# Layer 0's 3x3 convolution by four half-width products, and half of the up projection moved behind the join

## The chip, the cores and the metric

One core of a Trainium2 chip runs the whole program. It has five engines with an instruction queue each: TensorE (PE; its weight loads are listed apart as PEld), VectorE (DVE), ScalarE (ACT), GpSimd (POOL) and SyncE (SP), which here only issues DMA. They are ordered by semaphores. The metric is the device time of one execution in microseconds (us). The profile is one profiled execution; its times count from the first instruction.

## The reference, cut to what matters

A batch of 16 images of 192 channels and 32x32 pixels goes through four layers. The change is in layer 0, whose core is this (shortened):

```
seq = x.reshape(b, c, h*w).transpose(0, 2, 1)
h = layernorm(seq);  x_in, z = split(h @ w_up + b_up, 2)        # 384 + 384 channels
x_act = silu(causal filter of 4 taps over x_in);  q, k = x_act @ w_q, x_act @ w_k;  v = x_in
hs = mlstm_scan(q, k, v, input gate, forget gate)               # 12 heads of 32
hn = per-head norm of hs
x1 = seq + ((hn + skip * x_act) * silu(z)) @ w_down + b_down
x2 = silu(seq @ w_lin + b_lin)
y = conv2d(x1 + x2, conv2_w, 3x3, pad 1) + conv2_b
y = leaky_relu(batch_norm over the 16 images(y))
```

Before this `seq` is a group norm of x. All of it is float32, and so is the kernel but for a few gate broadcasts in bfloat16. Layers 1 to 3 (an attention layer, a deformable convolution, a gated convolution) follow, and are not changed.

## The kernel before, in words

Layer 0 works image by image. Channels lie on partitions: 192 channels are a tile of 128 and a rest of 64, and the rest of the image's upper 16 rows lies on partitions 0 to 63, that of its lower 16 rows on 64 to 127. PSUM is eight banks of 512 float32 columns. `Banks.take` and `Banks.hold` deal them out in turn; whoever gets a bank waits first for the one who last emptied it. `hold` keeps a bank out of the turn until `drop`.

The order of each engine's queue is written out by hand in `stages` (L1349). Each part of the work is a Python generator for each engine, and a `yield` is a step; `weave` takes steps of several generators in proportion. All engines run the same sequence of steps, so that "after step 16 of the scan" is a place in each queue. For image b the sequence is:

- the first 5 of 18 steps of `conv(b - 1)`, the convolution of the image before;
- `project(b)`: the gates, q and k (L935), with 2 convolution steps ahead of the broadcast of the gates (L943, L949);
- `scan(b)`: 24 steps (8 chunks of 128 positions by 3 groups of 4 heads), woven with the last 11 convolution steps, and from step 8 on with `ahead(b + 1)`, the group norm and the layer norm of the next image. In a step PE makes scores s (L1053), for which DVE lays out q on a diagonal (L1087) and which DVE multiplies by the decay (L1100), and PE adds the products with v (L1018, L1023). A chunk begins with transposes of k and v (L1041, L1046; DVE and ACT empty them, L1106 and L1125), and ends with the state's update (PE L1032, DVE L1073, L1079);
- `norm(b)`: a chain on DVE and ACT (L1151 to L1177) over the scan's output `osb`, woven with `enter(b + 1)`, the six blocks of the next image's up projection on PE (L706, L709), the first three for x_in, the last three for z, which ACT empties (L778, L781: SiLU);
- `join(b)`: PE multiplies by w_lin (L1213 to L1219), ACT takes its SiLU into `sl` (L1277), DVE adds (L1250); PE transposes the normed output (L1227), DVE adds the skip and multiplies by the gate (L1256, L1258), PE multiplies by w_down (L1238, L1240), DVE adds (L1265) and writes the padded images `ypa` and `ypb`; in between DVE runs the causal filter of the next image (L739, L743), and ACT copies two halo rows (L1279, L1280).

The convolution (L1288 to L1321) takes nine taps. For the 128 upper output channels a step is one tap: two products over the 128 channels (L1299, 512 columns each) and two over the 64 rest channels (L1301), which run side by side on two halves of the array's rows, nine steps in all. The 64 last output channels take nine more steps, where the two halves of the image run side by side on the array's column halves (L1313), and the rest channels on both (L1315). The upper part holds two banks, the last one holds one. ACT adds the bias into `yo` (L1327), DVE takes statistics (L1335), SP stores (L1341, L1345). `yo`, `sl` and `lnr` are one buffer; therefore `act_join` waits for the stores and statistics of image b - 1 before it writes `sl` (L1273 to L1275).

## Time and profile before

| | us |
|---|---|
| median of 3 runs | 8928.08 |
| lowest and highest run | 8906.81, 8931.55 |
| the profiled execution's own time | 8917.17 |
| its span, first to last instruction | 8915.4 |
| layer 0, of it | to about 3391 |

The page gives for each engine its busy time and share of the span, then the span in 40 slices with the busy tenths of each, the clock granted to TensorE in tenths, and DMA. The chain of waits is the work that ended last, followed back. The timeline lists instructions in order; an idle time ahead of one stands in square brackets with what ended it. A float32 product is recorded as two instructions. The page's slices of layer 0 are the first 15.

### The profile page before, as it was taken

To read this page: it belongs to the slowest core of one execution; us is meant where nothing else is said; L and a number is where in the kernel's file an instruction comes from. 1 tells how busy PE (TensorE), PEld (TensorE's weight loads), DVE (VectorE), ACT (ScalarE), POOL (GpSimd) and SP (SyncE) were. 2 spreads that over 40 slices of the span, in tenths; PEclk is the share of its full clock that TensorE was granted. 3 is DMA by queue.
4 is the path that set the end of the run, shared out by engine and by line. 5 is a ranking of instruction groups with operands and counts; after the bars stand their busy time and mean duration, and the time that the engine had idled before them with its cause. 6 is when DMAs were issued, how large, how long until landed. Compare 5 with 4: busy or idle time off the path is not lost.

```text
span 8915.4 us, 92950 instructions
## 1 busy us (share of the span) xinstructions
PE 7633.1 (86%) x34478; PEld 3414.6 (38%) x34478; DVE 5788.5 (65%) x10165; ACT 3557.1 (40%) x6596; POOL 1926.9 (22%) x1640
## 2 busy tenths in 40 slices
PE   7999999999999985668888888888888888888867
PEld 4444444444444441123333333333333333333333
DVE  5666666666666663357667667766766766766774
ACT  3343333334434332433543543443444354354330
POOL 1111111111111110012322321431341232132152
PEclk9999999999999996668889888888989888888988
DMA  1111111111111112024444543544544444354375
GB/s 63 36 36 36 36 36 41 36 39 44 46 42 40 36 34 71 4 75 119 151 130 116 165 140 105 157 150 110 156 152 126 117 156 137 104 163 142 101 222 141
DMA packets 244195, 849.57 MB, mean 95 GB/s; under 512 B 46412, under 2 KB 49176, under 8 KB 243360
## 3 DMA queue, kind: packets, MB, share of 16 engines
q1 hardware_dynamic: 150272, 388.71, 16.2%
q0 software_dynamic: 92160, 453.06, 16.0%
q8 instruction: 274, 4.49, 0.2%
q10 hardware_dynamic: 1312, 1.87, 0.1%
q14 instruction: 177, 1.45, 0.1%
HBM read 602.10 MB, written 89.68 MB: 78 GB/s over the span
## 4 chain that ended last, share of the span: by engine, by line
PE 62%; DVE 22%; ACT 8%; DMA 3%; issue 3%; SPq 1%; POOL 1%; ACTq 0%; DVEq 0%; POOLq 0%
PE ps L2106 10%; PE ps L2566 5%; DVE arena L1818 4%; PE ps L2351 4%; PE ps L1053 4%; PE ps L1299 3%; PE ps L1023 3%; PE ps L2116 3%; PE ps L935 3%; PE ps L2577 2%; PE ps L2547 2%; PE ps L2237 2%; PE ps L1301 2%; PE ps L1313 2%; PE ps L2044 2%
## 5 line engine op out<-in xcount | busy, mean ns | idle before, releaser
L2384 POOL DMA_INDIRECT arena<-img,arena x1152 | 1365.9, 1186 | 2723.7 <-DMA img<-arena 1845.5
L2281 DVE SCALAR_TENSOR_TENSOR arena<-arena 128x384 f32<-128x384 f32 x1152 | 749.6, 651 | 641.7 <-DMA arena<-img,arena 638.0
L1818 DVE TENSOR_REDUCE arena<-ps 128x2 f32<-128x1024 f32 x768 | 894.2, 1216 | 337.1 <-PE ps L2085 334.3
L967 POOL TENSOR_TENSOR arena<-arena 128x512 f32<-128x512 f32 x384 | 437.1, 1143 | 2778.4 <-DMA arena<-decay 2778.4
L1959 ACT ACTIVATE arena<-ps 128x512 f32<-128x512 f32 x1536 | 818.0, 603 | 347.3 <-PE ps L2116 344.8
L2566 PE MATMUL ps<-arena 128*64 128x512 f32 x3072 | 833.4, 669 | 129.3 <-DMA arena<-arena 73.1
L2106 PE MATMUL ps<-arena 128*64 128x512 f32 x3072 | 937.9, 713 | 0.0
L2351 PE MATMUL ps<-arena 128*96 128x128 f32 x4608 | 616.7, 291 | 52.2 <-DVE arena L2270 52.0
L2351 PEld LDWEIGHTS ps<-arena 128*96 128x96 f32 x4608 | 563.3, 175 | 230.6 <-issue 230.2
L1053 PE MATMUL ps<-arena 128*128 128x512 f32 x768 | 446.8, 666 | 86.1 <-DVE arena L1073 46.6
L935 PE MATMUL ps<-arena 128*128 128x512 f32 x1152 | 507.2, 597 | 0.0
L1100 DVE TENSOR_TENSOR arena<-ps,arena 128x512 f32<-128x512 f32 x384 | 265.4, 691 | 334.1 <-PE ps L1053 296.8
L2287 DVE SCALAR_TENSOR_TENSOR arena<-arena 128x192 f32<-128x192 f32 x1152 | 480.6, 418 | 0.0
L2116 PE MATMUL ps<-arena 32*128 32x512 bf16 x1536 | 358.9, 440 | 139.4 <-ACT arena L1959 81.5
L1132 ACT ACTIVATE arena<-arena 128x128 f32<-128x128 f32 x1536 | 476.4, 389 | 0.4
L2085 PE MATMUL ps<-arena 32*128 32x512 bf16 x1536 | 284.9, 416 | 167.5 <-DVE arena L1818 143.0
L1087 DVE COPY arena<-arena 32x128 f32<-32x128 f32 x1536 | 403.6, 263 | 16.8
L2566 PEld LDWEIGHTS ps<-arena 128*64 128x64 f32 x3072 | 208.5, 147 | 522.7 <-issue 462.5
L1023 PE MATMUL ps<-arena 128*128 128x33 f32 x3072 | 392.0, 273 | 0.1
L1023 PEld LDWEIGHTS ps<-arena 128*128 128x128 f32 x3072 | 391.9, 199 | 0.3 <-DVE arena L1100 0.3
L1923 ACT ACTIVATE arena<-arena 96x1024 bf16<-96x1024 f32 x96 | 97.7, 1052 | 696.4 <-DVE arena L1828 696.4
L2116 PEld LDWEIGHTS ps<-arena 32*128 32x128 bf16 x1536 | 74.5, 94 | 745.1 <-ACT arena L1959 640.8
(336 smaller groups left out, 11667.9 us busy)
## 6 DMA issues: line engine op xcount, KB each, us to landing
arena<-arena SPq DMA_DIRECT2D x1024, 144.5 KB, 2.9
arena<-decay SPq DMA_DIRECT2D x384, 256.0 KB, 3.2
img<-arena SPq DMA_DIRECT2D x162, 384.0 KB, 2.6
arena<-img,arena POOLq DMA_INDIRECT x1152, 4.5
arena<-y SPq DMA_DIRECT2D x16, 768.0 KB, 6.4
arena<-x SPq DMA_DIRECT2D x16, 768.0 KB, 6.3
...
```

The lines of the kernel that those rows point to most:

```text
L935: i = pe.matmul(ps[:, :], w[:, c, 128 * m:128 * m + 128], xa[:, c, H(h)], start=c == 0, stop=c == 2)
L1023: i = pe.matmul(po[:, 33 * h:33 * h + 33], px[:, 128 * j:128 * j + 128], v1[:, 33 * h:33 * h + 33], start=False, stop=j == 3)
L1053: pe.matmul(ps[:, :], kk[:, g, sl], self.qd[n % 3].rearrange("p a b -> p (a b)"), start=True, stop=True).then_inc(*S.mark("s_pe", b, n))
L1818: dve.tensor_reduce(out, self.wides[B.at("max", b, g, n, h) // 2].rearrange("p (a b) -> p a b", a=2), AX.X, AL.max).then_inc(*S.mark("max_ ...
L1959: act.activation(self.p[n % 6], B("score", b, n)[:, :], ACT.Exp).then_inc(*S.mark("p_act", b, n))
L2106: pe.matmul(o[64 * m:64 * m + 64, :], self.va[:, tb, 64 * hd:64 * hd + 64], self.p[n % 6], start=tb == 0, stop=tb == 7).then_inc(*S.mark(" ...
L2116: pe.matmul(ps[:, :], ks[r, hd // 3, 128 * tb:128 * tb + 128], qs[r, hd // 3, H(h)], start=True, stop=True).then_inc(*S.mark("score_pe", b ...
L2281: dve.scalar_tensor_tensor(gb[:, 0:384], gb[:, 384:768], pp[:, 1, n:n + 1], gb[:, 0:384], AL.mult, AL.add).then_inc(*S.mark("corner_x", b, n))
L2287: dve.scalar_tensor_tensor(self.tk[n // 9 % 2][:, n % 9, :], gb[:, 192:384], pp[:, 0, n:n + 1], gb[:, 0:192], AL.mult, AL.add).then_inc(*S ...
L2351: i = pe.matmul(ps[0:96, 128 * k:128 * k + 128], tk[:, tap, 96 * k:96 * k + 96], C["ID"], start=tap == 0, stop=tap == 8)
L2384: pool.indirect_dma_start(self.g[n % 6], None, img, bass.IndirectOffsetOnAxis(ap=ii[:, n:n + 1], axis=0)).then_inc(*S.landed(f"{self.tag}g ...
L2566: i = pe.matmul(ps[64 * t:64 * t + 64, :], self.dg[J % 2][:, o:o + 2, :].rearrange("p a b -> p (a b)"), win, start=n == 0, stop=n == 2)
```

## The change

- The convolution goes by four products for two neighbouring columns: from the padded image four part images are made of columns 0 to 3 of each overlapping group (0 - 2, 1 + 2, 2 - 1, 3 - 1), of 16 columns a row; each is multiplied by its own filter; products 0 + 1 + 2 give the even column and 1 - 2 + 3 the odd one. Products 0 and 3 share one bank's halves with 1 and 2 such that DVE adds them.
- `ypa`, `ypb` become `ya` (34x34) and `yb` (50x34, the rest channels of both halves on all partitions), which lie over `osb`. POOL clears both in each image, behind the norm's reciprocal (`pool_norm`), and makes the part images in the join (`pool_join`): `va` over the gate buffer `zs` of the image that the join has finished, `vb` for the rest channels. ACT's two halo copies grow from 32 to 512 columns.
- PE's 18 steps: three blocks n (upper channels of image half 0, of half 1, last channels of both), three filter rows, two pairs of products. Each block holds two banks.
- ACT empties 256 columns with the bias into `p1`; DVE adds it to the first bank, adds and subtracts the fourth quarter, and then takes the statistics: three more DVE operations a block. The stores wait for DVE.
- `sl`/`yo` gets a buffer of its own, `lnr` shares `sq1`.
- `stages`: the z half of `enter(b)` goes from the norm to behind the join, ahead of the convolution; the 18 steps fall 4, 2, 9 in the scan, 3 in the norm (before 5, 2, 11, 0).
- Once, at the start, DVE makes the combined filters (eight operations). The arena grows by 700 columns; one digit pair of `PACE` (the pacing of layers 1 to 3 in image 1) changes from 24 to 31.

```
-    def pe_enter(self, pe, b):
+    def pe_enter(self, pe, b, part):
...
-        for m in range(6):
+        for m in range(3 * part, 3 * part + 3):
...
+    def pool_norm(self, pool, b):
+        yield from skip(7)
+        pool.wait_ge(*self.S("norm_dve", b, "inv"))
+        pool.memset(self.ya, 0.0)
+        pool.memset(self.yb, 0.0).then_inc(*self.S.mark("zero", "pad", b))
+        yield
+    def pool_join(self, pool, b):
+        S, ya, yb, va, vb = self.S, self.ya, self.yb, self.va[b % 2], self.vb
+        parts = ((0, 2, AL.subtract), (1, 2, AL.add), (2, 1, AL.subtract), (3, 1, AL.subtract))
+        pool.wait_ge(*S("zero", "pad", b))
+        for key, r0, r1 in (("upper", 0, 17), ("last", 0, 34), ("lower", 17, 34)):
+            if key == "last":
+                pool.wait_ge(*S("conv_pe", b - 1, 2))
+                pool.wait_ge(*S("halo", b, 1))
+                for n, q in enumerate((0, 3, 1, 2)):
...
+                    t = pool.tensor_tensor(vb[r, n % 2], y[:, :, i:i + 31:2], y[:, :, j:j + 31:2], op)
+            else:
+                pool.wait_ge(*S("join_dve", b, "y", 0 if key == "upper" else 2))
...
+                for q, (i, j, op) in enumerate(parts):
+                    t = pool.tensor_tensor(va[:, q, r0:r1, :], ya[:, r0:r1, i:i + 31:2], ya[:, r0:r1, j:j + 31:2], op)
+            t.then_inc(*S.mark("parts", b, key))
     def pe_conv(self, pe, b):
...
+        pe.wait_ge(*S("prep0", "u", 1, 3))
+        pe.wait_ge(*S("parts", b, "lower"))
+        for n in range(3):
+            banks = []
+            for q, by in enumerate(("first", "y")):
+                ps, free = B.hold(("conv", b, n, q), ("conv_dve", b, n, by))
+                pe.wait_ge(*free)
+                banks.append(ps)
+            out = [banks[q in (1, 2)][:, 256 * (q in (2, 3)):256 * (q in (2, 3)) + 256] for q in range(4)]
+            m = slice(128, 192) if n == 2 else slice(0, 128)
+            halves = list(enumerate(both)) if n == 2 else [(n, slice(0, 128))]
+            for y in range(3):
+                for n2, pair in enumerate(((0, 1), (3, 2))):
+                    rows = lambda h: slice(16 * h + y, 16 * h + y + 16)
+                    for q in pair:
+                        for h, r in halves:
+                            pe.matmul(out[q][r, :], part(0, y, q, m), flat(va[:, q, rows(h), :]), start=y == 0 and n2 == 0, stop=False)
+                    for t, q in zip(both, pair):
+                        for h, r in halves:
+                            i = pe.matmul(out[q][r, :], part(1, y, q, m)[t], flat(vb[t, n2, rows(h), :]), start=False, stop=y == 2 and n2 == 1)
+                    if y == 2 and n2:
+                        i.then_inc(*S.mark("conv_pe", b, n))
+                    yield
+            for q in range(2):
+                B.drop(("conv", b, n, q))
     def act_conv(self, act, b):
...
+            yield from skip(6)
+            act.wait_ge(*S("conv_pe", b, n))
+            act.wait_ge(*S("conv_dve", b if n else b - 1, n - 1 if n else 2))
+            act.activation(self.p1, self.B("conv", b, n, 1)[:, 0:256], ACT.Identity, bias=self.W["C2B"][:, n // 2:n // 2 + 1]).then_inc(*S.mark("conv_act", b, n))
+    def dve_conv(self, dve, b):
...
+            yield from skip(6)
...
+            dve.tensor_tensor(y, one.rearrange("p (s n) -> p s n", s=2), self.p1.unsqueeze(1).to_broadcast([128, 2, 256]), AL.add).then_inc(*S.mark("conv_dve", b, n, "first"))
+            dve.wait_ge(*S("conv_dve", b, n, "first"))
+            dve.tensor_tensor(y[:, 0, :], y[:, 0, :], two[:, 256:512], AL.add)
+            dve.tensor_tensor(y[:, 1, :], y[:, 1, :], two[:, 256:512], AL.subtract).then_inc(*S.mark("conv_dve", b, n, "y"))
+            dve.wait_ge(*S("conv_dve", b, n, "y"))
             dve.bn_stats(self.stats[:, n, b, :], self.yo[:, n, :]).then_inc(*S.mark("conv_dve", b, n))
     def sp_conv(self, sp, b):
...
+        yield from skip(6)
+        sp.wait_ge(*S("conv_dve", b, 2, "y"))
...
-        run(enter(0))
+        run(enter(0, 0))
         for b in range(NB):
             g = conv(b - 1) if b else iter(())
-            run(some(g, 5))
+            run(enter(b, 1))
+            run(some(g, 4))
...
-            weave((scan(b), 24), (g, 11))
+            weave((scan(b), 24), (some(g, 9), 9))
             if b + 1 < NB:
-                weave((norm(b), 8), (enter(b + 1), 6))
+                weave((norm(b), 8), (g, 3), (enter(b + 1, 0), 3))
             else:
-                run(norm(b))
+                weave((norm(b), 8), (g, 3))
             join(b)
```

## Rows read from the trace of the kernel before

**Rows 1.** The page: busy times, and PE's busy tenths in 40 slices.

```profile
PE 7633.1 (86%) x34478; PEld 3414.6 (38%) x34478; DVE 5788.5 (65%) x10165; ACT 3557.1 (40%) x6596; POOL 1926.9 (22%) x1640
...
PE   7999999999999985668888888888888888888867
```

**Rows 2.** Stretches of one image: length, busy PE, PEld, DVE, ACT, POOL, clock, DMA.

```profile
2007.00:2037.30 30.30, 30.30 (x177) 19.18 (x177) 26.89 (x68) 14.59 (x44) 8.82 (x8) 1.00 0.40 113
2037.30:2095.10 57.80, 53.13 (x270) 31.31 (x269) 36.71 (x105) 23.24 (x66) 12.17 (x11) 0.94 0.13 42
2095.10:2119.10 24.00, 22.96 (x66) 7.27 (x65) 20.34 (x16) 17.56 (x23) 0.00 (x0) 1.00 0.05 12
2119.10:2136.20 17.10, 13.96 (x60) 6.27 (x60) 16.57 (x24) 2.11 (x4) 0.00 (x0) 1.00 0.00 0
```

**Rows 3.** The chain of waits through norm and join: start, us, what.

```profile
2108.12 3.36 DVE arena L1167
...
2115.80 3.36 DVE arena L1177
2119.16 1.99 DVE arena L1250 x3
2121.15 0.67 DVE arena L1256
```

**Rows 4.** The timeline of PE in the same image: start, us, instruction, [idle before].

```profile
2033.27 1.08 PE L1313 MATMUL ps<-arena 128*64 128x512 f32 x4
2034.28 1.08 PE L1315 MATMUL ps<-arena 64*64 64x512 f32 x4
2035.29 1.12 PE L1053 MATMUL ps<-arena 128*128 128x512 f32 x2
...
2082.75 1.49 PE L1053 MATMUL ps<-arena 128*128 128x512 f32 x2 [3.19 <-DVE arena L1073]
...
2095.16 1.97 PE L706 MATMUL ps<-arena 128*128 128x512 f32 x4
...
2113.00 1.99 PE L1213 MATMUL ps<-arena 128*128 128x512 f32 x4
...
2136.23 1.98 PE L1299 MATMUL ps<-arena 128*128 128x512 f32 x4 [1.14 <-DVE arena L1265]
2138.14 1.13 PE L1301 MATMUL ps<-arena 64*128 64x512 f32 x4
2139.20 1.99 PE L1299 MATMUL ps<-arena 128*128 128x512 f32 x4
...
2198.69 1.32 PE L1053 MATMUL ps<-arena 128*128 128x512 f32 x2 [1.93 <-DVE arena L1087]
2199.80 3.40 PE L1299 MATMUL ps<-arena 128*128 128x512 f32 x4
```

**Rows 5.** PE in the last image's join, where nothing is woven into the norm.

```profile
3328.86 4.67 PE L1227 MATMUL ps<-arena 128*128 128x128 f32 x24 [14.54 <-DVE arena L1177]
3335.11 2.81 PE L1240 MATMUL ps<-arena 128*128 128x512 f32 x6 [1.57 <-DVE arena L1258]
```

**Rows 6.** Groups of DVE and ACT instructions: busy us, mean ns of one, idle before.

```profile
L1100 DVE TENSOR_TENSOR arena<-ps,arena 128x512 f32<-128x512 f32 x384 | 265.4, 691 | 334.1 <-PE ps L1053 296.8 <-issue 31.5
L1106 DVE TENSOR_TENSOR arena<-ps,arena 128x384 f32<-128x384 f32 x128 | 70.0, 547 | 0.0
L115 ACT ACT_TABLE_LOAD x65 | 83.4, 1283 | 104.4 <-PE ps L501 51.7 <-DVE arena L798 43.3 <-DVE arena L2702 6.9
```

**Rows 7.** From issue to landing of the y stores of L1345.

```profile
DMA to landing us min/median/max: 2.2/2.4/3.6
```

**Rows 8.** POOL's mask and DVE's diagonal copy: duration ns min/median/max.

```profile
L967 POOL TENSOR_TENSOR arena<-arena x384: 1084/1091/2075, 120.3 to 3298.5; 128x512 f32<-128x512 f32 x192
L1087 DVE COPY arena<-arena x1536: 150/218/1156, 137.6 to 3303.9; 32x128 f32<-32x128 f32 x192
```

134 lines of the change are left out of this document (59 added, 75 removed).

## The prediction

> **What bounds the kernel now.** I read the page first: PE is busy in 86% of the span, DVE in 65%, and in layer 0 (the first 15 slices) PE stands at nine tenths [rows 1]. So PE looks like the bound. Then I cut one image of layer 0 (period 205 us) into its stretches [rows 2]. In the first scan stretch (chunks 1 to 3) PE is busy in all of 30.3 us, but DVE already in 26.9. In the rest of the scan PE has 53.1 of 57.8 us, DVE 36.7, at a mean granted clock of 0.94. In the norm PE is nearly full (23.0 of 24.0), yet what sets its end is another engine: the chain of waits goes from one DVE reduction to the next (2108.12, 2115.80) and on through the join's DVE operations [rows 3]. In the join DVE is busy 16.6 of 17.1 us. So PE work taken away counts in convolution, project and scan; in norm and join, 41 us of the 205, it doesn't, and anything added to DVE or ahead of it does. These are the two scales on which I weigh the change.
>
> **The convolution on PE.** A full tap step is 2136.23 to 2138.14 = 1.91 us for two K=128 products (a float32 product is two passes, so four) and 1.06 up to 2139.20 for the two side by side (two passes long), 2.97 us [rows 4]. The two passes of difference are 0.85, so a pass of 512 columns is 0.43 us, one of 256 columns 0.215, and each group pays 0.2 more, for the change of tile shape. A step of the last block is 1.01 + 1.01 = 2.02 [rows 4], 0.15 a change. Before: 9 x 2.97 + 9 x 2.02 = 44.9 us. After, blocks 0 and 1 have 12 steps of 4 x 0.215 + 0.2 + 2 x 0.215 + 0.2 = 1.69; block 2 has 6 of 4 x 0.215 + 0.15 + 2 x 0.215 + 0.15 = 1.59, if the four 64x64 quarters run side by side (if only two do, 2.02, that is 2.6 us more an image). Sum 29.8: 15.1 us less PE work an image. By place: in front 4 steps, 6.8 (before 5, 14.9); ahead of the gates' broadcast 3.4 (5.9, so -2.6); in the scan 6 x 1.69 + 3 x 1.59 = 14.9 (2 x 2.97 + 9 x 2.02 = 24.1, so -9.2); in the norm 4.8 (0).
>
> **Front.** In front of project stand now three blocks of the up projection and four steps: a block is (2113.00 - 2095.16)/6 = 2.97 [rows 4], so 8.9 + 6.8 = 15.7 against 14.9 + 1.14 of wait for y. -0.3, if the part images are ready 8.9 us after the last w_down product.
>
> **POOL's part images.** They are not in the trace as such; POOL's nearest operation is the mask, 512 elements in 1.09 us [rows 8], 2.13 ns an element. "upper" and "lower" are four operations of 272, 2.4 us each, "last" four of 544, 4.7 us. The last can start after the second y and two halo copies of 512 columns (0.63 each, an estimate from the 0.69 of a 512-column DVE operation [rows 6]). From the second y: 1.3 + 4.7 + 2.4 = 8.4, while PE has its third w_down product (2.8, [rows 5]) and 8.9 us, 11.7 in all. 3.3 us of slack at the best. But this work reads SBUF at the same time as DVE's filter. [Rows 8]: the diagonal copy takes 0.218 us in the median and 1.156 at most, about one mask operation more. So DVE waits out a POOL operation: first the two filter operations ahead of the second y, then those ahead of the third. Serialised, the 2.1 us of filter ahead of the second y and up to 4.7 us behind it use the slack up. I take +1.0 us of PE waiting for "lower" (bounds 0 and 4; 4 is all of "last" in series less the slack).
>
> A rule of the Trainium skill bears on this: "SBUF — State Buffer", section "SBUF: two separate sides", has DVE and GpSimd share a port pair by an exclusive lock, also where a DVE operation has two SBUF inputs and GpSimd reads SBUF. The filter's scalar_tensor_tensor has two. By the rule every overlap is in series, which is the upper bound of 4 us; by the median copy of [rows 8], most operations are not hit. The same skill's "GPSIMD Engine Reference", section "Performance pitfalls for Q7 kernels", has reads with a step above 8 bytes cost half as much again; the parts read every second float, 8 bytes. No row here shows a strided POOL operation.
>
> **The join: where I expect the gain to go.** In `stages` the third block's DVE part runs when the convolution's generator is asked for the 19th time. `weave` does that after the norm's last step, so behind L1177 in DVE's queue. Call L1177's end T (2119.16 before). DVE then does: add 512 columns from PSUM 0.69; two of 256 columns, 0.40 each by the line through 691 and 547 ns for 512 and 384 columns [rows 6]; so y stands at T + 1.5, statistics behind it. Three things hang on that:
> - The banks. Following the turn of the eight banks, the w_lin products of image b get the banks that the third block gave back, which wait for "first" and "y" of that evacuation (in most images both, at times only "first"). So L1213 to L1219, which before ran in the norm's cover (2113.00), now start at T + 1.5. PE has then been idle since its third x_in block (2095.16 + 3 x (1.59 + 2.97) = 2108.8), some 11 us. After a gap of 14.54 us, 24 transposes took 4.67 us [rows 5], for 2.8 where the gap was 1.15: a clock at the 1.2 GHz level for the first microseconds, 1.9 us lost. The four halves of `lin` take 4.0 us + 1.9, SiLU's first input comes after 3.0 + 1.9: T + 6.4.
> - The store. SP issues two DMAs at T + 1.5, 0.55 apart; landing takes 2.4 [rows 7]: T + 4.5. `act_join` waits for it, but `lin` is later.
> - The table. Before, SiLU's table was loaded already for z; now ACT comes from Exp/Ln and loads it behind these waits: 1.28 us [rows 6].
> So SiLU 1 ends at T + 6.4 + 1.3 + 0.7 = 8.4, SiLU 3 (which the second DVE add needs) 1.3 later, two adds of 0.7 each: the first skip at T + 11.1, where before it was at T + 2.0 [rows 3]. The norm itself ends 0.2 earlier. Join: +8.9 us for each of 15 images. Lower bound 7.0 (full clock all along), upper 10.5 (low clock also in the w_down products, which again have a gap ahead).
>
> **The scan.** PE's 9.2 us are not all span. (a) The first step's convolution now needs the bank of the k transpose, so it waits for DVE's score product and L1106 (0.7 + 0.55 after s); in the trace it started without that wait, but at half clock, 3.40 us for 1.98 [rows 4]. Its saving of 1.3 is gone, and the low clock lasts longer: +1.3 + 0.9. (b) Chunks 1 to 3: PE work 30.3 - 2.9 = 27.4, DVE 26.9 less 1.3 of statistics = 25.6. Two engines that hand work to each other at 93% don't run at 100%: +1.2 (bounds 0 and 2.5). (c) Two banks are held to the scan's end, before one: the transposes and scores of later chunks now wait for L1073 or L1106 one place earlier, four chunks x 0.3: +1.3. (d) Block 1's evacuation behind step 16 puts 1.5 us on DVE in the layer norm's chain: +0.8; the convolution step now ahead of L681 fills a gap: -0.8. Sum -9.2 + 4.7 = -4.5 (bounds -8.5 and -2). The gap of 3.19 ahead of step 21 and the low clock behind it [rows 4] stay.
>
> **Sum.** An image: +8.9 + 1.0 - 0.3 - 2.6 - 4.5 = +2.5; times 15: +37. Once: the filters at the start, eight operations of 576 elements, 0.76 and less each: +5.9, on the way to the first layer norm. At the end the last convolution: -15.1, the part images uncovered +5.6, low clock +1.9, evacuation +1.4: -6.2. POOL's clears lie in the norm, while DVE waits for ACT. Layers 1 to 3: 0. Total +37 on the profiled execution's 8917 (span 8915): 8954. The median of the runs is 11 above that execution, so the median after: 8928 + 37 = 8965.
>
> **Rivals.**
> - A, the scan gives PE's gain back in full and the join costs less: DVE keeps pace as it does in the trace's second scan stretch (36.7 of 57.8 busy, [rows 2]). -8.5 in the scan, join +7.0, POOL 0: -4.4 an image, -66 in all: 8862. Decided by whether PE's wait at the join stays under 11.4 us (8.5 + 2.6 + 0.3). Chance 0.22 for this and anything faster; within it 0.03 that the join's waits are covered altogether (-15 x 15 = -225: 8700), against which speaks that DVE is queued in order.
> - B, gain and loss cancel: scan -6.5, join +8.9, POOL 0: -0.5 an image: 8921 to 8950. Chance 0.22.
> - C, the part images are late, the lock being paid in full: +4 for +1.0, and the quarters run two by two (+1.5 of it on the span): +7 an image: 9033. Against it, the slack of 3.3. Chance 0.16.
> - The forecast: 0.40, with a range of its own of 8935 to 9000. With A and C the range is 8870 to 9050. 0.3% of the time, 27 us, is what a measurement of this kernel can tell from none. Faster by more: A and 0.02 of B, 0.24; within: the rest of B and the forecast's lower end, 0.26; slower: 0.50.
>
> **What would show it.** After the norm's last DVE operation: three operations of the convolution, then an idle DVE of some 7 us; L1213's successor with an idle of 10 us or more, ended by DVE; a table load ahead of the join's SiLU (if it starts before T + 3, the join term is wrong). The scan about 98 us long for 102.6; a step of block 0 at 1.69, of block 2 at 1.59 (2.02 if quarters go in twos). PE waiting for POOL ahead of the convolution: none for A, 1 us for the forecast, 4 for C. Wrong altogether if the period falls by 5 us or more, or rises by 7.

## The result: slower by 1.9%, more than four times the forecast's loss and outside its range

The changed kernel takes 9084.43 us (median of 8 runs, 9060.79 to 9098.14), the kernel before 8916.80 beside it (8 runs). The ratio is 1.0189, with a 95% interval of 1.0169 to 1.0208. Forecast were 8965 and a range of 8870 to 9050: the direction holds, the size does not. The loss is 168 us beside the kernel before, where 37 was forecast.

The profiled execution of the changed kernel has a span of 9080.7 us, against 8915.4 before: +165.3. Cut at two events, the norm's last DVE operation of the first image and of the last one, it comes to:

| stretch | before | after | difference | forecast |
|---|---|---|---|---|
| start, to the first image's norm | 258.3 | 264.6 | +6.3 | +5.9 |
| 15 periods of images | 3070.5 | 3283.3 | +212.8 | |
| last norm to the end of layer 0 | 63.7 | 66.5 | +2.8 | |
| layers 1 to 3 | 5522.8 | 5466.2 | -56.6 | 0 |

The last image's join and conv lie in the third row, which the forecast had as join +8.9 and end -6.2, +2.7 together. The first row proves nothing: from the start to the first image's norm the seven traces of the kernel before and of those made from it take 257.1 to 265.9 us, and the twelve of the changed one and of those made from it 255.1 to 270.9, so a difference of 6 us is within what single executions differ by. So two things are off, with opposite signs: the images cost far more than forecast, and layers 1 to 3 got shorter, which nobody had asked of them. The two errors hide each other in part.

The image, in medians over ten of them (images 4 to 13), by the same events on both traces:

| stretch of an image | before | after | difference | forecast |
|---|---|---|---|---|
| norm's end to the first skip | 1.9 | 10.8 | +8.9 | +8.9 |
| first skip to the gates' product (L912, now L928) | 30.0 | 33.4 | +3.4 | +0.7 (front -0.3, POOL +1.0) |
| gates to the scan's first s | 47.6 | 45.05 | -2.5 | -2.6 |
| scan | 103.0 | 108.8 | +5.8 | -4.5 |
| end of the scan to the norm's end | 23.3 | 23.65 | +0.35 | -0.2, inside the join's term |
| period | 205.9 | 221.7 | +15.8 | +2.5 |

The page's first part and two of its rows in 40 slices, for the changed kernel (engine, busy us, share, instructions):

```profile
PE 7508.4 (83%) x35246; PEld 3535.1 (39%) x35246; DVE 5921.9 (65%) x10317; ACT 3521.3 (39%) x6566; POOL 2224.4 (24%) x1862
...
PE   7888888888888887467888888888888888888877
...
PEclk8998888898888888568989998889888888989888
```

PE's busy time fell by 125 us only [rows 1], though the 15 us of products that the change takes from an image would be 240 over sixteen images; in layer 0 it now stands at eight tenths, where it stood at nine. The third row is the clock that was granted: eight tenths in most of layer 0, where the page of before has nine throughout. The work went, and idle time and a lower clock took its place.

The stretches of one image of the changed kernel (columns as in rows 2: length, busy time of PE, PEld, DVE, ACT, POOL, granted clock, DMA). They are join to first skip, front, project, and the scan in two parts:

```profile
2025.60:2036.40 10.80, 9.28 (x40) 4.48 (x40) 4.19 (x9) 3.13 (x4) 0.00 (x0) 0.77 0.11 24
2036.40:2069.70 33.30, 28.31 (x95) 11.31 (x93) 22.33 (x24) 7.89 (x11) 16.59 (x13) 0.95 0.00 0
2069.70:2114.80 45.10, 41.56 (x134) 18.70 (x132) 22.24 (x35) 20.44 (x31) 5.22 (x4) 0.97 0.08 25
2114.80:2176.50 61.70, 57.66 (x340) 41.51 (x340) 52.43 (x147) 24.63 (x78) 17.54 (x16) 0.94 0.27 82
2176.50:2223.10 46.60, 37.17 (x170) 21.77 (x164) 22.57 (x58) 15.33 (x41) 4.36 (x4) 0.78 0.12 34
```

The last line is the one to look at. In the scan's last part PE is busy in 37.2 of 46.6 us at a granted clock of 0.78; before, the last 57.8 us (a longer part, chunks 4 to 7) had 53.1 at 0.94 [rows 2]. Cut by the starts of the scores (L1053, now L1069), in medians over ten images:

| part of the scan | before | after |
|---|---|---|
| chunk 0 | 13.8 | 14.3 |
| chunks 1 to 3 | 30.4 | 29.4 |
| chunks 4 and 5 | 27.6 | 29.8 |
| chunk 6 | 17.1 | 22.1 |
| chunk 7, to the last copy of the output | 13.7 | 12.9 |

The scan's growth lies in chunks 4 to 6, and most of it in chunk 6.

What happens there is in PE's timeline of the changed kernel (start, us, instruction; idle ahead of it and what ended it in brackets):

```profile
2185.86 0.55 PE L1057 MATMUL ps<-arena 128*128 128x128 f32 x3 [2.92 <-DVE arena L1089]
2186.24 0.49 PE L1062 MATMUL ps<-arena 128*128 128x128 f32 x3
2188.22 2.08 PE L1069 MATMUL ps<-arena 128*128 128x512 f32 x2 [1.49 <-DVE arena L735]
...
2192.21 1.98 PE L1355 MATMUL ps<-arena 128*64 128x256 f32 x8
2194.11 1.13 PE L1358 MATMUL ps<-arena 64*64 64x256 f32 x8
...
2209.80 0.90 PE L1062 MATMUL ps<-arena 128*128 128x128 f32 x3 [3.98 <-DVE arena L1089]
```

L1057 and L1062 are the transposes of a chunk's k and v (`kt` and `v1` in the code); each needs a bank, and the bank in turn still holds a state that DVE copies out at L1089 (before: L1073). Before, PE came to its v transpose at this point with 0.4 us to wait and had one long wait, of 3.2 us, in the whole part [rows 4]. Now it waits 2.9, 1.5 and 4.0. And the conv step between two waits, 1.60 us at full clock, takes 1.98 + 1.13 less their overlap, 2.97. The clock of these stretches, with the same columns as above:

```profile
2187.60:2197.80 10.20, 9.58 (x31) 4.97 (x32) 3.44 (x7) 3.40 (x8) 2.18 (x2) 0.50 0.08 26
2197.90:2208.00 10.10, 7.92 (x39) 4.57 (x37) 5.88 (x13) 4.97 (x12) 1.09 (x1) 1.00 0.11 28
2208.10:2218.30 10.20, 8.50 (x32) 5.00 (x33) 5.21 (x18) 4.48 (x14) 0.00 (x0) 0.50 0.00 0
```

A granted clock of 0.50 is the 1.2 GHz level, of 1.00 the 2.4 GHz one. An image has 48.1 us at the lower level on average, where it had 12.3. The scan's share of it is 28.5 us in the median, before 12.0, and PE does in them what it would do in half the time. The images of the changed kernel differ among themselves in the same way: with the same code, a scan of 105.6 us has 22.8 us at half clock, and one of 112.5 has 38.7.

### The profile page after: what moved, and what is told of

The parts are those of the page before. It is cut to its first block, busy times and chain, and to the rows that moved or that the text cites. A ratio compares the mean times of both kernels' runs of the same rounds, so it can differ in the third digit from the quotient of the medians.

```text
span 9080.7 us, 94896 instructions
## 1 busy us (share of the span) xinstructions
PE 7508.4 (83%) x35246; PEld 3535.1 (39%) x35246; DVE 5921.9 (65%) x10317; ACT 3521.3 (39%) x6566; POOL 2224.4 (24%) x1862
## 3 DMA queue, kind: packets, MB, share of 16 engines
q1 hardware_dynamic: 150272, 388.71, 15.8%
q0 software_dynamic: 92160, 453.06, 15.8%
## 4 chain that ended last, share of the span: by engine, by line
PE 58%; DVE 23%; ACT 9%; issue 4%; DMA 3%; POOL 3%; SPq 1%; ACTq 0%; DVEq 0%; POOLq 0%
PE ps L2157 10%; PE ps L2617 5%; DVE arena L1869 4%; PE ps L1069 4%; PE ps L2402 4%; PE ps L1355 3%; PE ps L2167 3%; PE ps L1039 3%; PE ps L951 3%; PE ps L2628 2%; PE ps L2598 2%; PE ps L1358 2%; PE ps L2288 2%; DMA arena<-img,arena 1%; PE ps L2095 1%
## 5 line engine op out<-in xcount | busy, mean ns | idle before, releaser
L2157 PE MATMUL ps<-arena 128*64 128x512 f32 x3072 | 935.9, 712 | 0.0
L2617 PE MATMUL ps<-arena 128*64 128x512 f32 x3072 | 813.6, 656 | 131.7 <-DMA arena<-arena 73.3
L1069 PE MATMUL ps<-arena 128*128 128x512 f32 x768 | 485.8, 719 | 89.3 <-DVE arena L1103 42.0
L951 PE MATMUL ps<-arena 128*128 128x512 f32 x1152 | 507.2, 596 | 0.0
L1103 DVE COPY arena<-arena 32x128 f32<-32x128 f32 x1536 | 422.7, 275 | 16.8
L1355 PE MATMUL ps<-arena 128*64 128x256 f32 (+1 forms) x1536 | 371.8, 454 | 63.5 <-POOL arena L1323 39.3
L2637 POOL TENSOR_TENSOR arena<-arena 128x768 f32<-128x768 f32 x64 | 95.6, 1506 | 1194.3 <-PE ps L2617 1193.9
```

The lines of the kernel that those rows point to most:

```text
L951: i = pe.matmul(ps[:, :], w[:, c, 128 * m:128 * m + 128], xa[:, c, H(h)], start=c == 0, stop=c == 2)
L1069: pe.matmul(ps[:, :], kk[:, g, sl], self.qd[n % 3].rearrange("p a b -> p (a b)"), start=True, stop=True).then_inc(*S.mark("s_pe", b, n))
L1355: pe.matmul(out[q][r, :], part(0, y, q, m), flat(va[:, q, rows(h), :]), start=y == 0 and n2 == 0, stop=False)
L2157: pe.matmul(o[64 * m:64 * m + 64, :], self.va[:, tb, 64 * hd:64 * hd + 64], self.p[n % 6], start=tb == 0, stop=tb == 7).then_inc(*S.mark(" ...
L2617: i = pe.matmul(ps[64 * t:64 * t + 64, :], self.dg[J % 2][:, o:o + 2, :].rearrange("p a b -> p (a b)"), win, start=n == 0, stop=n == 2)
```

## The experiments

Each kernel ran beside the kernel before on the same chip; the ratio is to that one. Stage times are medians over ten images, as in the table above.

### The join: e1_scan12

The changed kernel with all late conv steps in the scan, so that the third block's evacuation stands ahead of the norm.

```diff
-            weave((scan(b), 24), (some(g, 9), 9))
+            weave((scan(b), 24), (g, 12))
             if b + 1 < NB:
-                weave((norm(b), 8), (g, 3), (enter(b + 1, 0), 3))
+                weave((norm(b), 8), (enter(b + 1, 0), 3))
```

> The changed kernel with 12 convolution steps woven into the scan and none into the norm, so that the third block's evacuation stands ahead of the norm in DVE's queue and the w_lin products have their banks during the norm. Theory (queue order costs the join 8.8 us an image): SiLU's input is there long before the norm ends, the first skip operation comes 2 to 3.5 us after L1193 and not 10.7; the three steps (4.8 us of PE work) go into the scan and fill part of its gaps: 6 to 8 us less an image, 8970 to 8995 in all. Rival 1 (the scan is bound by DVE and banks, its PE gaps take the three steps for nothing): 8.5 to 9 us less, 8950. Rival 2 (the join's wait is the half clock after the norm's idle PE, not the order of the queues): first skip still 8 us or more behind L1193, 9084.

Measured: 8993.64 us, ratio 1.0089 (1.0063 to 1.0116). From the norm's end to the first skip it is 1.91 us again, as before. The period falls from 221.7 to 214.9 only: the three steps and the evacuation now lie in the scan, which goes to 111.1. So the join's +8.9 hangs on the place of the third block (e1 moves its three PE steps together with its evacuation; the wait that goes is the one for DVE's L1383, below); what it leaves is a scan that is 8 us longer than before's for 4.4 us less conv work in it (six steps of 1.69 and six of 1.59 for 24.1 us).

How the chain runs in the changed kernel's join is seen in DVE's and in ACT's timeline:

```profile
2025.55 0.68 DVE L1380 TENSOR_TENSOR arena<-ps,arena 128x512 f32<-128x512 f32 x1
2026.26 0.42 DVE L1382 TENSOR_TENSOR arena<-arena,ps 128x256 f32<-128x256 f32 x1
2026.60 0.41 DVE L1383 TENSOR_TENSOR arena<-arena,ps 128x256 f32<-128x256 f32 x1
2027.05 0.70 DVE L1385 BATCH_NORM_STATS2 arena<-arena 128x6 f32<-128x512 f32 x1
2033.88 0.75 DVE L1266 SCALAR_TENSOR_TENSOR arena<-arena 128x512 f32<-128x512 f32 x1 [6.13 <-ACT arena L1291]
...
2031.86 1.28 ACT L115 ACT_TABLE_LOAD   x1 [12.54 <-PE ps L1231]
2033.16 1.84 ACT L1291 ACTIVATE arena<-ps,arena 128x512 f32<-128x512 f32 x3
```

DVE ends the norm at 2025.6, empties the third block by 2027.0, and then idles 6.1 us for SiLU, which waits for the table and w_lin's product. That product waited 11.9 us for DVE's L1383, as PE's waits over layer 0 show (us in total, times, longest):

```profile
PE ps L1229 <- DVE arena L1383: 167.0, 14, 11.9
PE ps L1062 <- DVE arena L1089: 54.7, 14, 4.0
...
PE ps L1057 <- DVE arena L1089: 41.0, 14, 2.9
PE ps L1355 <- POOL arena L1323: 39.3, 15, 6.5
...
PE ps L1355 <- DVE arena L1122: 20.1, 15, 1.3
```

### The order of the z half alone: e2_zhalf and e3_products

e2 is the kernel before with the z half of the up projection behind the join; e3 the changed kernel with it back in the norm.

```diff
e2, on the kernel before:
+            run(enter(b, 1))
             run(some(g, 5))
...
-                weave((norm(b), 8), (enter(b + 1), 6))
+                weave((norm(b), 8), (enter(b + 1, 0), 3))
e3, on the changed kernel:
+        run(enter(0, 1))
...
-            run(enter(b, 1))
...
-                weave((norm(b), 8), (g, 3), (enter(b + 1, 0), 3))
+                weave((norm(b), 8), (g, 3), (chain(enter(b + 1, 0), enter(b + 1, 1)), 6))
```

> The kernel before with one part of the change alone: the z half of the up projection behind the join, ahead of the nine-tap convolution. Theory (norm and join are bound by DVE, so that PE work taken out of the norm is not given back): the 8.9 us of PE work land on the path in full, less the 1.1 us wait for y: +7.8 us an image, about 9035 against 8917 before. Rival (PE at half clock after an idle stretch in the norm slows the join as well): +9.5 us or more, over 9060. Rival 2 (PE still bounds the norm): +0 to +3, under 8965.

> The changed kernel with the z half back in the norm (4, 2, 9, 3 convolution steps as in the changed kernel). Theory (the convolution's start is set by POOL's part images, so that the z half behind the join is free): PE waits some 11 us ahead of the convolution instead of working 8.9 and waiting 2.3; the same time, 9065 to 9110 (1.3 us an image less where SiLU's table is loaded before the join, up to 1.7 more where a longer wait lowers the clock). Rival (POOL is early, the z half costs its 8.9 us): 8 us an image less, 8965.

Measured: e2 9014.83 us, ratio 1.0118 (1.0097 to 1.0140), period +6.4: the front grows by 7.5 us, and 1.5 come back in the norm, which the theory did not have. e3 9117.95, ratio 1.0225 (1.0206 to 1.0245), with the same median period as the changed kernel (221.9 and 221.7); the total is 8 us over the theory's range, and no run says why. PE's waits in e3 say why:

```profile
PE ps L1355 <- POOL arena L1323: 166.7, 15, 11.2
PE ps L1229 <- DVE arena L1383: 83.7, 14, 6.0
```

Without the z half in front of it the convolution waits 11.1 us an image for POOL's part images. So the move costs some 6 us by itself, because it puts work where the front has no idle PE, and the four products need it all the same: it is the cover of POOL.

### POOL's part images: e4_noparts

The changed kernel with 9 of POOL's 12 operations an image left out (three are still made).

```diff
-                for n, q in enumerate((0, 3, 1, 2)):
+                for n, q in ((2, 1), (3, 2)):
...
-                for q, (i, j, op) in enumerate(parts):
+                for q, (i, j, op) in ((3, parts[3]),):
```

> The changed kernel with 9 of POOL's 12 part image operations in the join left out (the convolution reads stale data there; all waits stay). Theory (POOL's chain behind the second y costs 2.3 us of PE wait and 1.5 us of half clock in the first step): 3.6 us an image less, 9025 to 9035. Rival 1 (the forecast's size): 1 us an image, 9069. Rival 2 (the lock between POOL and DVE's filter also delays the third y and the filter's end): 5 us or more an image, under 9010.

Measured: 9004.10 us, ratio 1.0102 (1.0073 to 1.0132). From first skip to gates it takes 29.5 us for 33.4, so POOL's term is +3.9 (forecast 1.0, upper bound 4). The scan falls by 2.6 too, where nothing of POOL's parts lies; it has less half clock (24.8 us for 28.5). With that the median is under 9010, in rival 2's range, though the front shows theory 1's size. In e3 as well, which leaves the scan's code alone, the scan is 106.1 us, 2.7 under the changed kernel's: a difference of this size in the scan can come from what lies outside it.

The durations of POOL's two kinds in the changed kernel, ns min/median/max, first and last start, form:

```profile
L1323 POOL TENSOR_TENSOR arena<-arena x128: 627/648/1637, 276.1 to 3578.4; 128x272 f32<-128x272 f32 x128
...
L1317 POOL TENSOR_TENSOR arena<-arena x64: 1085/2008/2095, 280.9 to 3575.4; 64x544 f32<-64x544 f32 x64
```

By itself an operation costs what was forecast: 0.63 us for 272 elements and 1.09 for 544 (forecast 0.6 and 1.17, from the mask [rows 8]). The median of L1317 is 2.01. And DVE's filter beside it:

```profile
2046.13 1.56 DVE L758 SCALAR_TENSOR_TENSOR arena<-arena 128x1024 f32<-128x1024 f32 x1
2047.67 0.69 DVE L1279 TENSOR_TENSOR arena<-ps,arena 128x512 f32<-128x512 f32 x1
2048.28 3.17 DVE L758 SCALAR_TENSOR_TENSOR arena<-arena 128x1024 f32<-128x1024 f32 x2
...
2053.02 6.09 DVE L758 SCALAR_TENSOR_TENSOR arena<-arena 128x1024 f32<-128x1024 f32 x3
```

POOL's part images in the same stretch:

```profile
2050.34 7.69 POOL L1317 TENSOR_TENSOR arena<-arena 64x544 f32<-64x544 f32 x4
2058.17 3.25 POOL L1323 TENSOR_TENSOR arena<-arena 128x272 f32<-128x272 f32 x4
```

In the kernel before each of these filter operations takes 1.27 to 1.29 us, all 144 of them. Here five of them (the lines of 3.17 and 6.09 us) take 9.26, 1.85 each, while POOL's take nearly twice their own time. The ends alternate: DVE's three last filter operations end at 2055.0, 2057.1 and 2059.1, POOL's L1317 between them at 2056.0 and 2058.0. So each of the two waits for the other in turn, and an operation of either kind takes 2.0 us there. The front pays 3.9 for it, next to the upper bound of 4.

The Trainium skill's "SBUF — State Buffer", section "SBUF: two separate sides", has the two engines exclude each other on a shared port, and by that rule every overlap is in series; the trace agrees, with the alternating ends and 2.01 us for 1.09; one of each kind in full series would be 1.09 + 1.28 = 2.37 us, so some 0.3 of it still overlaps. The same skill's "GPSIMD Engine Reference", section "Performance pitfalls for Q7 kernels", puts its penalty on steps above 8 bytes only; these read with a step of 8, and the trace agrees with no penalty (0.63 us for 272 elements, 2.3 ns each, for the mask's 2.1).

### DVE's evacuation: e5_tinyevac

```diff
-            dve.tensor_tensor(y, one.rearrange("p (s n) -> p s n", s=2), ...
+            dve.tensor_tensor(y[:, :, 0:2], ...[:, :, 0:2], ...
-            dve.tensor_tensor(y[:, 0, :], y[:, 0, :], two[:, 256:512], AL.add)
-            dve.tensor_tensor(y[:, 1, :], y[:, 1, :], two[:, 256:512], AL.subtract)
+            dve.tensor_tensor(y[:, 1, 0:2], y[:, 1, 0:2], two[:, 256:258], AL.subtract)
```

> The changed kernel with VectorE's three adds behind each block of the convolution cut to two of their columns (two instructions of 4 columns and one of 2 in place of 0.68 + 0.35 + 0.46 us per block; the output is not the reference's). It asks how much of the scan's 108.8 us (before: 103.1; forecast 98) is VectorE's added work between its own steps of the chain. Theory 1 (what failed in the scan is PE's lost cover, its held banks and the half clock; the evacuation is small): the adds save 1.5 us of VectorE per block, two blocks lie in the scan, and the chain is VectorE's only in part, so the scan falls by 0 to 1.5 us, the period by 0.5 to 2.5 with the block that lies in front of the join's wait, and the median comes to 9045 to 9075. Rival (VectorE's work sets the scan's pace, and the chain pays each of its microseconds and the clock that falls behind it): scan at or below 105.5, period 4 or more less, median under 9025.

Measured: 9055.05 us, ratio 1.0155 (1.0138 to 1.0172); scan 106.4 (-2.4), join -0.7, period -2.9. The median is in theory 1's range, and the scan's share lies between the two: more than the 1.5 that theory 1 allowed it, less than the rival's 3.3. But e3 and e4 have 2.7 and 2.6 us less in the scan with its code untouched, so this run doesn't show that the evacuation costs the scan 2.4 us: it bounds it. The three operations are 1.5 us per block on DVE, and the scan pays at most 2.4 for two blocks. The forecast had +0.8.

### The places of the conv steps: e6_place

```diff
+        def placed(b, g, at):
+            s = scan(b)
+            for n in range(24):
+                next(s)
+                for _ in range(at.count(n)):
+                    next(g, None)
+            run(s)
...
-            weave((scan(b), 24), (some(g, 9), 9))
+            placed(b, g, (0, 2, 5, 8, 11, 14, 17, 20, 22))
```

> The changed kernel with its nine conv steps of the scan put behind the scan's steps 0, 2, 5, 8, 11, 14, 17, 20 and 22 instead of 0, 2, 5, 8, 10, 13, 16, 18 and 21: the three late ones go to where PE waits for the copies of the state (behind step 17 in front of kt(6) it waited 2.92 us, in front of the last v1 3.98). Nothing else changes; the number of steps and of products is the same. Theory 1 (the saved conv work left the chain of the state uncovered, and the gaps pull the clock down): the wait in front of kt(6) falls from 2.9 to about 1, the scan from 108.8 to 104 to 107 us, median 9000 to 9060. Rival (the chain behind the state is VectorE's and the order of PE's filling doesn't move it: gaps come up elsewhere of the same sum): scan within 1 us of 108.8, median 9065 to 9105.

Measured: 8999.90 us, ratio 1.0087 (1.0070 to 1.0104). The scan takes 102.2 us: -6.6, more than theory 1 gave it, for the place of five of the nine steps. The median of the whole is at the theory's lower end. The wait for the state's bank is still there, but in front of the convolution's new block, with the same 2.9 us; the one that goes is half of the last:

```profile
PE ps L1355 <- DVE arena L1089: 41.0, 14, 2.9
...
PE ps L1057 <- DVE arena L735: 28.5, 14, 2.8
...
PE ps L1062 <- DVE arena L1089: 26.8, 14, 2.3
```

In means over the 14 images after the first, the scan is 5.6 us shorter than the changed kernel's (103.1 for 108.7). PE's idle time in it falls by 1.6 us only (12.9 to 11.3), its time at half clock by 9.2 (29.6 to 20.4), which gives at most 4.6 more. So most of what the places bring is clock again, and not waiting.

### Products of zeros where PE waits: e7_filler

```diff
+        def filler(b):
+            if b:
+                for _ in range(14):
+                    pe.matmul(B("conv", b - 1, 2, 0)[:, 0:100], W2, self.zz, start=False, stop=False)
...
+            if c == 6:
+                filler(b)
             ps, free = B.take(("kt", b, c), ("kt_dve", b, c))
...
+            if c == 7:
+                filler(b)
             ps, free = B.take(("v1", b, c), ("v1_act", b, c))
```

> The changed kernel with 14 products of 100 columns of zeros (added into an accumulation that is open, so the sum stays) on PE in front of kt(6) and again in front of the last v1 of images 1 to 15: the two places where PE idles 2.9 and 4.0 us in the scan and behind which its granted clock stood at half for 10.2 us (from 2187.6 and 2208.1 on in the image read). They carry nothing; each set costs PE about 14 x 0.1 us at most at full rate 1.2 to 1.6 us. Theory 1 (of the scan's +5.8 us over before the half clock is the larger part, and the idle PE brings it): the two stretches at half clock go or get shorter (48.1 us of half clock per image to 30 or less), the scan falls by 2 to 5 us although PE does more, median 9005 to 9055. Rival (the half clock only stretches what waits for VectorE anyway, and the order of the work is the bound): the clock comes back but the scan stays within 1 us or grows by up to 3, median 9070 to 9130.

Measured: 9005.69 us, ratio 1.0091 (1.0073 to 1.0109). The scan takes 100.6 us, 8.2 less than the changed kernel's and 2.4 less than before's, although PE does 6.6 us of work more; the join takes 0.9 us of it back. The image's second line is free of half clock to the end:

```profile
2055.70:2066.00 10.30, 8.06 (x18) 4.03 (x18) 7.26 (x20) 3.37 (x12) 1.09 (x1) 0.50 0.08 27
2066.10:2157.50 91.40, 85.48 (x546) 61.97 (x547) 68.03 (x187) 37.66 (x110) 20.80 (x19) 1.00 0.23 70
```

This is the experiment that decides. Nothing in the order, the banks or DVE's work was touched; PE was only kept busy in two waits. The scan comes to within some 2 us of the 98.5 that the forecast's -4.5 would give. A set of 14 takes PE about 3.3 us, twice what was expected of it. The half clock was not a thing that stretched idle time: it was on the chain.

The Trainium skill's "TensorE: Matmul & The Clock Gate", section "HAM oscillation — how this bites in real kernels", describes bursts of matmuls parted by waits, each of which starts at the low clock again. The trace agrees: waits of 2.9 and 4.0 us with 10.2 us at 0.50 at each of them, and none once they are filled.

### One bank more: e8_heldbank

The kernel before, with one more bank held through its last block.

```diff
+        _, free = B.hold(("conv", b, 3), ("conv_act", b, 2))
+        pe.wait_ge(*free)
         for tap in range(9):
...
+        B.drop(("conv", b, 3))
```

> The kernel before with one bank of PSUM more held by the convolution through its last block (taken with a wait when the last block begins, given back when it ends), otherwise unchanged. The changed kernel holds two banks per block for one; the forecast put this at +1.3 us per image. Theory 1 (a bank less for the scan's short tiles costs a wait of PE now and then): period 0.5 to 2.5 us over before's 205.9, median 8925 to 8955. Rival 1 (the banks are the hidden cost of the changed scan: +5.8 where -4.5 was forecast): period +4 or more, median over 8975. Rival 2 (no cost at all, the rotation has room): within 0.3% of before, 8890 to 8943, ratio's interval over 1.

Measured: 9019.37 us, ratio 1.0104 (1.0087 to 1.0122). The period grows by 9.1, all of it in the scan (112.2): rival 1. PE's waits in this kernel, and the one that answers in the kernel before:

```profile
PE ps L1046 <- DVE arena L1073: 45.0, 14, 4.0
...
PE ps L1053 <- DVE arena L720: 20.8, 14, 1.5
```

```profile
PE ps L1046 <- DVE arena L1073: 6.1, 14, 0.4
```

The same places wait as in the changed kernel, though nothing of the four products is in it. In the medians of the images PE idles 2.1 us more in the scan (7.0 for 4.9) and has 12.9 us more at half clock (24.9 for 12.0). Half of 12.9 is 6.5; with the 2.1 it makes 8.6 of the 9.1. By this sum one bank costs some 2 us of waiting, and the clock behind it three times as much. It is shown on the kernel before; no run gives the changed kernel its bank back, so how much of the changed scan's 5.8 us the two banks make stays open.

### Put together: e10_together, e11_filled, e12_beforefill

e10 takes e1's order, a placement of the twelve steps, and two small waits. e11 adds e7's products of zeros. e12 gives the kernel before the same help.

```diff
e10:
-            weave((scan(b), 24), (some(g, 9), 9))
+            placed(b, g, (0, 2, 4, 6, 8, 11, 13, 15, 17, 19, 20, 22))
...
-        pe.wait_ge(*S("parts", b, "lower"))
+        pe.wait_ge(*S("parts", b, "last"))
...
+                if n == 0 and y == 2:
+                    pe.wait_ge(*S("parts", b, "lower"))
...
+            act.table(ACT.Silu)
             act.wait_ge(*S("join_pe", b, "lin", n))
```

> The changed kernel with four things of the order alone: all twelve late conv steps in the scan and none in the norm, so that the evacuation no longer stands between the norm and the join (as in e1_scan12); the twelve put behind the scan's steps 0, 2, 4, 6, 8, 11, 13, 15, 17, 19, 20 and 22, so that the last block opens its two banks in the middle of the scan and PE has work where it waited late; the lower part's wait taken only at the third step of the first block, which is the first one that reads those rows; SiLU's table asked for before the wait for w_lin's product. Theory (join term restored by the order, scan term a matter of cover and clock): out to skip 1.9, skip to gates 33.7 - 2.3 - 1.3 = 30.1, gates to the first s 45.05, scan 111.1 (e1) - 6.6 (e6) = 104.5, norm 23.1, sum 204.7 for before's 205.9, median 8880 to 8915. Rival (the two held banks cost the scan whatever the order, as e8's one more bank cost before's scan 9 us): scan 108 or more, period 208 or more, median over 8945.

> e10_together with e7's products of zeros on PE (14 of 100 columns in front of kt(6) and in front of the last v1). Theory (the idle of PE late in the scan brings the half clock, and the half clock was most of what the changed scan lost): the two late stretches at half clock go, scan 3 to 6 us under e10's, period 199 to 202, median 8815 to 8870, ratio to before 0.989 to 0.995. Rival (VectorE's chain bounds the scan once PE is placed well, so the clock brings nothing more): within 0.3% of e10_together.

> The kernel before with the table asked for before the wait and with one set of the 14 products of zeros in front of the scan's step 18, where its PE waits 3.2 us for VectorE and where its second stretch at half clock begins. It asks whether what helps the changed kernel would have helped before as well, so that the two convolutions are compared fairly. Theory 1: the table's 1.28 us comes off the join (period -1.3), the half clock (12.3 us per image) halves and gives 1 to 3 us more, median 8850 to 8895. Rival (before's single late stretch lies where VectorE bounds anyway): only the table's part, or nothing: 8893 to 8920.

Measured: e10 8873.53 us, ratio 0.9953 (0.9937 to 0.9968), period 205.0 (1.9, 29.5, 45.0, 105.3, 23.1, by the stretches of the table); e11 8813.09, ratio 0.9888 (0.9871 to 0.9904), period 201.5 with a scan of 100.75. Both medians lie just under the theory's ranges; the stretches of e10 add up to 204.8, for 204.7 expected. The sum of the single effects holds. e12 came out slower than before, 8962.97, ratio 1.0051 (1.0036 to 1.0065), its scan 2.6 us longer, outside both expectations. Its products stood in front of step 18, and the wait of 3.2 us [rows 4] is in front of step 21, as the forecast itself says: I had miscounted. Where PE is not idle, such products cost their own 3.3 us. And the table load could bring nothing there, as z's SiLU has loaded it.

### The digits of PACE: e13_digits_back, e14_digits_alone

```diff
e13, on the changed kernel:
-        "2053100202000000033643...
+        "2052400202000000033643...
e14, on the kernel before: the reverse
```

> The changed kernel with the one digit pair of PACE set back from 31 to 24; layer 0 untouched. Theory (the digits alone give the later layers most of their 54 us): from the last norm to the end 5575 to 5585 for 5532.7, the stall of 18.9 us of PE ahead of the first product of line 2351 is back, median 9120 to 9135, ratio about 1.023. Rival (the later layers are shorter because the changed layer 0 leaves something behind, the arena's addresses or the shape of the tail): within 0.3% of the changed kernel's 9084.

> The kernel before with the new digit pair and nothing else changed. Theory: 5586.5 from the last norm to the end becomes about 5540, median 8865 to 8880, ratio 0.994 to 0.996. Rival (it needs the changed layer 0): within 0.3% of before, 8893 to 8943.

Measured: e13 9115.17 us, ratio 1.0243 (1.0213 to 1.0273); e14 8889.59, ratio 0.9980 (0.9962 to 0.9997). Both lie between theory and rival, outside the ranges of either. Against the changed kernel's 1.0189, the old digits cost e13 0.5%, 48 us; in e14 the new ones bring 0.2%, 18 us. The place is one wait of PE in image 1's gather. PE's timeline there, first of the kernel before and then of e14:

```profile
3938.46 0.60 PE L2116 MATMUL ps<-arena 32*128 32x512 bf16 x4 [2.56 <-ACT arena L1966]
3958.00 1.56 PE L2351 MATMUL ps<-arena 128*96 128x128 f32 x6 [18.93 <-DVE arena L2270]
```

```profile
3957.27 0.60 PE L2116 MATMUL ps<-arena 32*128 32x512 bf16 x4 [2.56 <-ACT arena L1966]
3958.35 1.09 PE L2116 MATMUL ps<-arena 32*128 32x512 bf16 x2 [0.47 <-ACT arena L1959]
...
3968.81 1.08 PE L2106 MATMUL ps<-arena 128*64 128x512 f32 x4
3969.82 0.68 PE L2351 MATMUL ps<-arena 128*96 128x128 f32 x4
```

With the old digits PE reaches the first product of L2351 before DVE has its input, and idles 18.9 us with all the next layers' work behind it; with the new ones several steps of the neighbouring stage come first and no wait is left. e13 has the wait back (19.2 us). From the last image's norm to the first GELU of layer 3 it is 833.3 us before and 802.6 in e14, 808.1 in the changed kernel and 837.6 in e13: 30 us, both ways. That is the digits' price on the profiles, and both medians (18 and 48) are compatible with it. The other 28.6 of the 56.6 us lie behind this point, and there single executions differ by more than that: from the first GELU to the end it is 4753 us before, 4725 in the changed kernel, but 4762 in e7 and 4783 in e15, with the same code; the changed kernel's 4725 is the lowest of all nineteen traces. I put no cause on them.

### A fair comparison: e15_filled3, e16_beforebest, e17_before2, e18_filled4

e15 is e11 with a third set of zeros, at the scan's first s; e16 the kernel before with the new digits and one set at step 21; e17 adds the set at the first s; e18 is e15 with a set in front of the norm's result.

```diff
e15 on e11, e17 on e16:
+                if n == 0:
+                    for _ in range(10):
+                        pe.matmul(ps[:, 0:100], W2, self.zz, start=True, stop=True)
                 pe.wait_ge(*S("qd", b, n))
e16, on the kernel before:
+                if n == 21:
+                    filler(b)
e18, on e15:
+                if h == 0 and g == 0:
+                    for _ in range(28):
+                        pe.matmul(ps[:, 0:100], self.W["C2"][:, 0, 0:128], self.zz, start=True, stop=True)
+                    pe.wait_ge(*S("norm_dve", b, "out"))
```

> e11_filled with 10 more products of zeros of 100 columns in front of the scan's first s, into that s's own bank, where PE waits 1.92 us for VectorE and behind which 10 to 14 us at half clock begin. Theory (idle brings the half clock): the stretch goes or gets shorter, scan 1 to 3 us less, median 8775 to 8805. Rival (what pulls the clock down there are the short products ahead of the scan, not this wait; or the head of the scan is VectorE's alone): within 0.3% of 8813, or up to 15 us slower.

> The kernel before with the new digits and the products of zeros in front of the scan's step 21, the step where its PE waits 3.2 us; e12 had them in front of step 18, where it is not idle, and lost 2.6 us an image by it. Theory 1 (half the late half clock of 6.8 us comes back, 0 to 1.5 us an image, as PE is the bound of its scan elsewhere): median 8845 to 8875, so e11_filled's 8813 is still faster by 0.4 to 0.7% and the four products are worth that once they are placed well. Rival (before gains as much from it as the changed kernel, 3 us an image or more): 8830 or less, and the four products bring nothing.

> e16_beforebest with the 10 products of zeros in front of the scan's first s as well. e16's scan has 3.4 us at half clock left (granted clock 0.99 over ten images), so there is little to fetch: by theory 1 (what counts is the half clock that is left) 0 to 1.5 us an image, median 8800 to 8830, and the four products keep 0.2 to 0.6% (e15's 8777). Rival (the first set lifts its scan by 3.5 us an image as it did from e11 to e15): median under 8785, and the four products bring nothing.

> e15_filled3 with 28 more products of zeros of 100 columns where PE waits 7 to 8 us for the norm's last multiplication, in front of the 24 transposes that took 4.83 us behind that wait for 2.8 at full clock. 28 take some 6.5 us at 0.234 each, so they end before the wait does. Theory (idle brings the half clock there too): the transposes take 2.8 us and the join gets 1 to 2 us shorter, period 196.7 to 198, median 8745 to 8770. Rival (VectorE's skip operations are the bound behind the first transposes, as after's 1.91 us from out to skip is the same at either clock): within 0.3% of 8777.

| kernel | us | ratio to before | period | scan |
|---|---|---|---|---|
| e11, four products | 8813.09 | 0.9888 (0.9871 to 0.9904) | 201.5 | 100.75 |
| e15, four products | 8776.93 | 0.9840 (0.9811 to 0.9868) | 198.7 | 97.2 |
| e18, four products | 8781.37 | 0.9862 (0.9830 to 0.9893) | 199.0 | 97.3 |
| e16, direct | 8825.69 | 0.9912 (0.9893 to 0.9931) | 201.9 | 99.1 |
| e17, direct | 8810.31 | 0.9883 (0.9852 to 0.9914) | 200.7 | 97.35 |

e15 does what its theory said: the stretch at half clock in the scan is gone, the scan takes 3.6 us less. e16 goes against me: the kernel before gains 4.0 us an image from 14 products of zeros in its one late wait, where I gave it 1.5 at most. e17 holds to theory 1: 1.2 us an image more, and e15 0.4% under it. e18 is the rival's: the period doesn't move, although the join's half clock goes, since the skip operations on DVE end that stretch. Half clock costs only where PE's work is what ends last.

Ten images at a stretch show both sides of it. Columns as above, one row each for the kernel before, the changed kernel, e8, e15 and e17:

```profile
955.70:3020.60 2064.90, 1935.41 (x7871) 947.44 (x7871) 1343.44 (x2721) 817.69 (x1762) 282.72 (x250) 0.97 0.13 39
```

```profile
1005.40:3227.50 2222.10, 1888.18 (x8351) 1036.48 (x8351) 1428.19 (x2811) 793.61 (x1741) 468.72 (x390) 0.89 0.12 36
```

```profile
985.90:3126.00 2140.10, 1991.20 (x7871) 974.13 (x7871) 1340.85 (x2721) 819.75 (x1762) 285.70 (x250) 0.94 0.13 38
```

```profile
931.30:2920.70 1989.40, 1847.45 (x9112) 1068.32 (x9112) 1452.04 (x2811) 791.60 (x1742) 472.17 (x390) 0.97 0.14 41
```

```profile
940.70:2948.50 2007.80, 1929.90 (x8353) 979.29 (x8352) 1351.34 (x2719) 816.14 (x1756) 284.04 (x250) 1.00 0.14 40
```

e15 is the fastest kernel of the study in its median, 1.6% under the kernel before. Against e17, which has the same help and the direct convolution, the four products gain 1.8 us an image (1989.4 for 2007.8 in ten), for 15.1 us less of conv work. The medians' intervals overlap (0.984 and 0.988), so in the whole time the two convolutions aren't told apart. What e15 wins over the kernel before it wins mostly by order, clock and the digits of PACE: e17 has the last two, with the direct convolution, and is 1.2% under the kernel before.

## Why the prediction was wrong, step by step

- **Join, +8.9 forecast, +8.9 measured.** The chain ran as written: three evacuation operations behind the norm's end T, w_lin's product 11.9 us idle and ended by L1383 (forecast some 11 and DVE), table load at T + 6.3 (T + 6.4), first skip at T + 10.8 (T + 11.1). e1 takes the cause away and the term goes.
- **Conv steps, 1.69 and 1.59 forecast.** Measured are 1.70 and 1.60 at full clock, with the four quarters side by side. Project: -2.5 for -2.6. The start's +6.3 for +5.9 is luck: single executions differ there by more (255.1 to 270.9 us with the changed layer 0). End of layer 0: +2.8 with a join in it, for +2.7.
- **POOL and front, +0.7 forecast, +3.4 measured.** A wrong size. I saw the lock's two bounds, 0 and 4, and took 1 because the median diagonal copy of [rows 8] isn't hit. But the copies are short and come one by one against a mask operation now and then; the parts run beside DVE's filter without a break on either side. The nearest row was one of another pattern. e4 gives 3.9. The bound of 4 was itself not what its text says: all of "last" in series less the slack is 4.7 - 3.3 = 1.4, and with the 2.1 us of filter 3.5.
- **Scan, -4.5 forecast, +5.8 measured: the step that failed.** It was to be -9.2 of PE work and +4.7 of four losses. The first part is right (conv work in the scan 14.9 us). (a), the first step's wait for its bank, is right: 1.34 us in 15 of 15. (b) is near: chunks 1 to 3 are 1.0 us shorter, for the 1.7 (2.9 less 1.2) that it makes. Two terms were too small. (c), two banks held, was +1.3; e8 shows 9.1 us for one bank in the kernel before, 2.1 as waiting and nearly all the rest by clock. And the clock: the forecast has 0.9 us for it in the whole scan and leaves the late stretch as it was. Measured are 8.0 us more of PE idle (12.9 for 4.9) and 16.5 us more at half clock (28.5 for 12.0), in which PE was busy for 82% (25.2 of the 30.6 us of three such stretches), so 6.8 lost. -9.2 + 8.0 + 6.8 is +5.6, against +5.8. (d), DVE's evacuation, was +0.8; e5 bounds it at 2.4.
- **The bounds of that term, -8.5 to -2, were too narrow** because each loss was bounded by itself. I added up waits as if a wait cost its length. Against that stand e7 (two waits filled, 8.2 us back in the changed scan) and e16 (one wait filled, 4.0 us back in the old one). What I had in hand to see it: a wait of 3.19 us with a low clock behind it, which I wrote down [rows 4] and kept as "stays".
- **Layers 1 to 3, 0 forecast, -57 measured.** I had the digit pair of PACE in my text on the change and costed it at nothing without looking at what it paces. 30 us of it are shown (e13, e14). Ahead of L2351 the trace of before had an idle PE of 18.9 us in plain sight. Without it, the miss would have been 150 us, not 120.
- **The rivals.** C was nearest: it has the parts late, the lock in full, as it came; its quarters in twos didn't come. A and B needed a scan of -6.5 or less; none had a scan that grows. The mark for "wrong altogether", a period that rises by 7 or more, is met with 15.8.
